# Placing the attention values by TensorE products instead of 24 transfers within SBUF

## The diff under test

The 24 transfers go. The values are multiplied on TensorE by a 0/1 matrix (`repeatI`, one row per key, a one in each column whose row of the chunk belongs to that key), 16 products of 128x32 for each batch, into the bank `pAV`; VectorE copies the bank to `vb` through a mask that keeps each head's own rows. The old `-BIG` pattern for the mask is made of the same matrix by ScalarE. All units of tokens are issued in one row, ahead of `Wo`; context, `Wk` and the small constants move to ScalarE's queue and the mask to SyncE's; unit 0 comes in two transfers. VectorE takes unit 1's layernorm around the keys, and GpSimd no longer clears `vb` and clears only the padding columns of `prob`.

```diff
 
-def key_rows(j, o, par):
-
-    at, end = PAD * j + (2 * o + par) * NK, PAD * j + (2 * o + par + 1) * NK
-    first = chunk_at(j, o, 0)
-    while at < end:
-        stop = min(end, (at // P + 1) * P)
-        yield at // P - first, at % P, at - (end - NK), stop - at
-        at = stop
+def rows_of(j, o, par, n):
+
+    at = np.arange(P) + P * chunk_at(j, o, n) - PAD * j
+    return (at >= (2 * o + par) * NK) & (at < (2 * o + par + 1) * NK)
 
 
...
-        a_in, wq_in, k_in, v_in, cb_in, rest_in, mask_in, sm_in, s8_in, bo_in, wo_in = (
-            sem(n) for n in ("a_in", "wq_in", "k_in", "v_in", "cb_in", "rest_in", "mask_in", "sm_in", "s8_in", "bo_in",
+        a_in, wq_in, k_in, bk_in, v_in, cb_in, rest_in, mask_in, sm_in, s8_in, bo_in, wo_in = (
+            sem(n) for n in ("a_in", "wq_in", "k_in", "bk_in", "v_in", "cb_in", "rest_in", "mask_in", "sm_in", "s8_in", "bo_in",
                              "wo_in"))
         f1_in = [sem(f"f1_in{i}") for i in range(4)]
         f2_in = sem("f2_in")
-        vb_in = sem("vb_in")
+        vsel_p, vb_ok = sem("vsel_p"), sem("vb_ok")
         out_w = sem("out_w")
 
         warm_ok = sem("warm_ok")
...
-        N_VB = sum(1 for j in range(JR) for o in range(C) for par in range(2) for _ in key_rows(j, o, par))
+        N_K, N_V, N_CB, N_REST = 2, 2, 2, 7
         block = ctx.enter_context(nc.Block())
 
         @block.sync
         def _(sp):
             chunks = "(c p) n -> p c n"
-            sp.dma_start(unit(0), x_u[0]).then_inc(x_in[0], 16)
+            for t in range(2):
+                sp.dma_start(xres[:, t, :], x_u[0][:, t, :]).then_inc(x_in[0], 16)
             sp.dma_start(cst[:, :], consts).then_inc(a_in, 16)
-            sp.dma_start(ctx_s[:, :, :], ctxT.rearrange(chunks, c=C)).then_inc(k_in, 16)
-            sp.dma_start(wk_s, WkT.rearrange(chunks, c=C)).then_inc(k_in, 16)
-            sp.dma_start(bk_s[:, :], bk).then_inc(k_in, 16)
             sp.dma_start(unit(1), x_u[1]).then_inc(x_in[1], 16)
+            sp.dma_start(mask_w[0:NK, :].rearrange("k (b q) -> k b q", b=NB),
+                         maskT.rearrange("b k q -> k b q")).then_inc(mask_in, 16)
             sp.dma_start(wv_s, WvT.rearrange(chunks, c=C)).then_inc(v_in, 16)
-            sp.dma_start(bv_s[:, :], bv.partition_broadcast(P)).then_inc(v_in, 16)
-            sp.dma_start(unit(2), x_u[2]).then_inc(x_in[2], 16)
+            sp.dma_start(bv_s[0:NK, :], bv.partition_broadcast(NK)).then_inc(v_in, 16)
             sp.dma_start(bo_s[:, :], bo.partition_broadcast(P)).then_inc(bo_in, 16)
-            sp.wait_ge(v_ok, 1)
-            sp.wait_ge(fill_ok, 1)
-            for j in range(JR):
-                for o in range(C):
-                    for par in range(2):
-                        h = 8 * o + 2 * j + par
-                        for n, row, k0, count in key_rows(j, o, par):
-                            sp.dma_start(vb[row:row + count, :, (2 * j + o) * 2 + n, par * DH:(par + 1) * DH],
-                                         v_sb[k0:k0 + count, :, h * DH:(h + 1) * DH]).then_inc(vb_in, 16)
+            for k in range(2, NU):
+                sp.dma_start(unit(k), x_u[k]).then_inc(x_in[k], 16)
             sp.dma_start(wo_s, WoT.rearrange(chunks, c=C)).then_inc(wo_in, 16)
-            for k in range(3, NU):
-                sp.dma_start(unit(k), x_u[k]).then_inc(x_in[k], 16)
             sp.dma_start(Wb_s[:, :], Wb.partition_broadcast(P)).then_inc(cb_in, 16)
...
             g = nc.gpsimd
-            own.did(g.memset(mask_s[64:P, :], 0.0))
+            own.did(g.memset(mask_s[64:P, 0:Q], 0.0))
             own.settle()
             pool.sem_inc(padfill_ok, 1)
             own.did(g.memset(mhalf[:, :], -0.5))
             own.did(g.memset(mround[:, :], -ROUND))
+            own.did(g.memset(prob.rearrange("p r (j n) -> p (r j) n", j=JR)[:, :, BK:PAD], 0.0))
             own.settle()
+            pool.sem_inc(fill_ok, 1)
+            own.did(g.memset(mask_s[64:P, Q:], 0.0))
+            own.settle()
+            pool.sem_inc(padfill_ok, 1)
 
             def root(n, tiles, counted, count, done):
...
             first_root(0)
-            own.did(g.memset(vb[:, :, :, :], 0.0))
-            own.settle()
-            pool.sem_inc(fill_ok, 1)
-            own.did(g.memset(prob[:, :, :], 0.0))
-            own.settle()
-            pool.sem_inc(fill_ok, 1)
+            first_root(1)
             own.did(g.memset(perm_all[:, :], 0.0))
             own.settle()
...
                 take(("gat", T, c), selT[:, c, :, 8 * T:8 * T + 8], lambda w: w[:, :].rearrange("p (g e) -> p e g", g=8))
 
 
+            act.dma_start(ctx_s[:, :, :], ctxT.rearrange("(c p) n -> p c n", c=C)).then_inc(k_in, 16)
+            act.dma_start(wk_s, WkT.rearrange("(c p) n -> p c n", c=C)).then_inc(k_in, 16)
             act.dma_start(wq_s, WqT.rearrange("(c p) n -> p c n", c=C)).then_inc(wq_in, 16)
+            act.dma_start(bk_s[:, :], bk).then_inc(bk_in, 16)
             act.dma_start(bq_s[:, :], bq).then_inc(wq_in, 16)
-            act.dma_start(neg_f[:, :], negI).then_inc(sm_in, 16)
-            act.dma_start(mask_w[0:NK, :].rearrange("k (b q) -> k b q", b=NB),
-                          maskT.rearrange("b k q -> k b q")).then_inc(mask_in, 16)
+            act.dma_start(rep_s[:, :], repeatI).then_inc(sm_in, 16)
+            turned(0)
             act.wait_ge(sm_in, 16)
-            a.copy(neg_b[:, :], neg_f[:, :]).then_inc(neg_ok, 1)
-            turned(0)
+            a.activation(neg_b[:, :], rep_s[:, 0:BK], ACT.Copy, scale=-BIG).then_inc(neg_ok, 1)
             act.wait_ge(mask_in, 16)
             act.wait_ge(padfill_ok, 1)
             a.copy(mask_s[0:NK, 0:Q], mask_u[0:NK, 0:Q]).then_inc(mask_ok, 1)
             queries(0)
+            act.wait_ge(padfill_ok, 2)
             a.copy(mask_s[0:NK, Q:], mask_u[0:NK, Q:]).then_inc(mask_ok, 1)
             for s in range(NU + 10):
...
                 if T == 0:
-                    dve.wait_ge(fill_ok, 2)
+                    dve.wait_ge(fill_ok, 1)
...
             def first_statistics(u):
-                dve.wait_ge(x_in[u], 16)
+                dve.wait_ge(x_in[u], 16 if u else 32)
                 statistics(2 * u, 2, u % 2, st1)
...
+            def spread_values(b):
+                dve.wait_ge(vsel_p, b + 1)
+                v.tensor_tensor(vb[:, b, :, :].rearrange("p u (m d) -> p (u m) d", d=DH),
+                                pAV[:, :].rearrange("p (n d) -> p n d", d=DH),
+                                headmask.unsqueeze(2).to_broadcast([P, 2 * H, DH]), ALU.mult).then_inc(vb_ok, 1)
+
             first_statistics(0)
             normalize(0)
+            first_statistics(1)
             dve.wait_ge(a_in, 16)
-            dve.wait_ge(k_in, 16 * N_K)
+            dve.wait_ge(bk_in, 16)
             for o in range(C):
                 dve.wait_ge(kproj, o + 1)
                 for par in range(2):
                     v.tensor_scalar(kbd[:, :, o, par * NK:(par + 1) * NK],
                                     pS4[:, o, 0:NB * NK].rearrange("p (b k) -> p b k", b=NB), bk_s[:, o:o + 1],
                                     parity[:, par:par + 1], ALU.add, ALU.mult).then_inc(k_ok, 1)
+            normalize(1)
+            dve.wait_ge(v_in, 16 * N_V)
+            dve.wait_ge(vproj, 1)
+            v.tensor_tensor(v_sb[0:NK, :, :], pAV[0:NK, :].rearrange("p (b d) -> p b d", b=NB),
+                            bv_s[0:NK, :].unsqueeze(1).to_broadcast([NK, NB, D]), ALU.add).then_inc(v_ok, 1)
             own.did(v.tensor_reduce(csum[:, :, :], ctx_s[:, :, :].rearrange("p c (b k) -> p c b k", b=NB), X, ALU.add))
             own.settle()
             for b in range(NB):
                 v.tensor_copy(cb_st[:, :, b, :], csum[:, :, b:b + 1].to_broadcast([P, C, P])).then_inc(cbst_ok, 1)
-            dve.wait_ge(v_in, 16 * N_V)
-            dve.wait_ge(vproj, 1)
-            v.tensor_tensor(v_sb[0:NK, :, :], pAV[0:NK, :].rearrange("p (b d) -> p b d", b=NB),
-                            bv_s[0:NK, :].unsqueeze(1).to_broadcast([NK, NB, D]), ALU.add).then_inc(v_ok, 1)
             for s in range(NU + 9):
                 if 0 <= s - 4 < NU:
                     shift(2 * (s - 4))
-                if 1 <= s < NU:
+                if s == 4:
+                    spread_values(0)
+                if 2 <= s < NU:
...
-                    pe.wait_ge(v_ok, 1)
-                    pe.wait_ge(vb_in, 16 * N_VB)
+                    pe.wait_ge(vb_ok, NB)
...
+
+            def select_values(b):
+
+                pe.wait_ge(v_ok, 1)
+                pe.wait_ge(sm_in, 16)
+                after(pe, vb_ok, b)
+                for j in range(JR):
+                    for o in range(C):
+                        for n in range(2):
+                            at, m = P * chunk_at(j, o, n) % PAD, (2 * j + o) * 2 + n
+                            ins = mm(pAV[:, 32 * m:32 * m + 32], rep_s[0:NK, at:at + P],
```

(45 more changed lines are left out.)

## What the kernel has to compute

```python
Q = (x_q @ Wq.T + bq)        # heads of 16
K = (ctx @ Wk.T + bk)
V = (ctx @ Wv.T + bv)
scores = where(attn_mask, -inf, Q @ K^T * scale)   # 16 heads, 77 keys
A = softmax(scores)
x = x + (A @ V) @ Wo.T + bo
x = x + expert_ffn(layernorm(x))      # 64 experts choose one of 16 tokens per group
x = x + linear_of_tokens_and_mean_context(layernorm(x))
x = x + int8_linear(layernorm(x))
```

## The kernel as it stood

| what | before |
|---|---|
| time, median of 3 runs | 294.79 us |
| time of the profiled execution | 293.89 us |
| its span | 291.8 us |
| PE (TensorE) busy | 226.9 us, 78% |
| DVE (VectorE) busy | 207.0 us, 71% |
| ACT (ScalarE) busy | 137.3 us, 47% |
| POOL (GpSimd) busy | 109.7 us, 38% |
| mean DMA rate over the span | 55 GB/s |

### One profiled run, no edit

How to read it: one execution, slowest core, us unless ns; L and a number is a source line. 1 busy time by engine, 2 the same in 40 slices (tenths; PEclk the granted TensorE clock), 3 DMA queues, 4 the chain that set the end, 5 groups by cost and what they waited for, 6 DMA issues and landing times. The chain is left out here.

```text
span 291.8 us, 5531 instructions
## 1 busy us (share of the span) xinstructions
PE 226.9 (78%) x2054; PEld 171.1 (59%) x2054; DVE 207.0 (71%) x393; ACT 137.3 (47%) x247; POOL 109.7 (38%) x137
## 2 busy tenths in 40 slices
PE   6645015899999999999897776899988999953560
PEld 4533004667777776665655554899966777732330
DVE  2640048999989999999967753137826899996891
ACT  2221004654727556474935656336864555520450
POOL 5740023030302303161566666000004577675293
PEclk9977556999999999999999997999999999998575
DMA  7300074000000000000039950001000000000026
GB/s 205 121 5 10 7 212 126 1 2 0 3 0 2 2 0 4 0 2 0 2 99 393 426 235 1 2 2 38 2 2 0 2 1 1 2 0 0 2 72 216
DMA packets 13298, 16.08 MB, mean 55 GB/s; under 512 B 4799, under 2 KB 11737, under 8 KB 12761
## 3 DMA queue, kind: packets, MB, share of 16 engines
q1 hardware_dynamic: 12548, 15.16, 15.4%
q10 hardware_dynamic: 725, 0.58, 0.6%
HBM read 13.48 MB, written 2.10 MB: 53 GB/s over the span
## 5 line engine op out<-in xcount | busy, mean ns | idle before, releaser
L402 POOL TENSOR_SCALAR var<-mv 128x2 f32<-128x2 f32 x32 | 7.7, 239 | 110.4 <-DVE mv L686 110.4
L515 ACT COPY arena<-pS 128x512 f32<-128x512 f32 (+2 forms) x51 | 26.0, 531 | 41.7 <-PE pS L968 21.4
L683 DVE BATCH_NORM_STATS2 st<-xres 128x6 f32<-128x256 f32 x64 | 24.0, 417 | 25.8 <-DMA xres<-in_x 25.2
L695 DVE TENSOR_SCALAR arena<-xres,mv,rstd 128x256 f32<-128x256 f32 x64 | 32.6, 550 | 8.8 <-POOL rstd L404 6.4
L515 ACT COPY arena<-pW 128x512 f32<-128x512 f32 (+2 forms) x29 | 15.1, 521 | 25.9 <-PE pW L1008 16.2
L730 DVE TENSOR_REDUCE mx<-pS 128x16 f32<-128x1232 f32 x16 | 23.0, 1435 | 3.1 <-PE pS L997 3.0
L404 POOL TENSOR_TENSOR rstd<-var,mhalf 128x2 f32<-128x2 f32 x32 | 23.1, 720 | 2.7
L741 DVE TENSOR_TENSOR arena<-pS,mx 128x1232 f32<-128x1232 f32 x16 | 23.0, 1439 | 0.5 <-DVE cb L824 0.3
L748 DVE TENSOR_REDUCE sm<-arena 128x16 f32<-128x1232 f32 x16 | 22.7, 1417 | 0.0
L541 ACT ACTIVATE arena<-arena 128x1232 f32<-128x1232 f32 x16 | 19.9, 1243 | 1.7 <-DVE arena L741 1.7
L645 ACT COPY arena<-pS 128x512 f32<-128x512 f32 x32 | 17.2, 592 | 7.2 <-PE pS L1218 7.2
(11 more groups left out here) (128 smaller groups left out, 537.1 us busy)
## 6 DMA issues: line engine op xcount, KB each, us to landing
arena<-in_f SPq DMA_DIRECT2D x8, 512.0 KB, 7.5
arena<-in_f SPq DMA_DIRECT2D x4, 1024.0 KB, 13.2
xres<-in_x SPq DMA_DIRECT2D x8, 256.0 KB, 5.1
out<-xres SPq DMA_DIRECT2D x8, 256.0 KB, 2.5
arena<-in_WqT ACTq DMA_DIRECT2D x1, 256.0 KB, 3.8
sel<-in_WkT SPq DMA_DIRECT2D x1, 256.0 KB, 5.0
sel<-in_WvT SPq DMA_DIRECT2D x1, 256.0 KB, 5.4
arena<-in_WoT SPq DMA_DIRECT2D x1, 256.0 KB, 2.9
```

Of the source, the lines that this page charges most:

```text
L515: a.copy(dst, src(wb[k])).then_inc(work_out[k], 1)
L683: own.did(v.bn_stats(st6[:, n, t, :], xres[:, T + t, :]))
L695: ins = v.tensor_scalar(dst(t), xres[:, T + t, :], mv[:, n, t, 0:1], rstd[:, n, t:t + 1], ALU.subtract, ALU.mult)
```

## Forecast, written ahead of the run

The transfers' queue was taken as the bound, leaving VectorE idle 21.92 us. Terms: -21.9 (wait) - 2 (start) + 1.4 (masked copies) + 2.5 (products and their wait) = -20.0 us, giving 274.8 us, range 271 to 280 us.

## Timing with the edit

Faster: a run takes 8.1% less time than it did.

The changed kernel took 272.74 us, the median of four runs (271.54 to 277.72), where the kernel before took 296.44 us in the four runs beside it (294.31 to 298.15). The ratio is 0.919 with a 95% interval of 0.908 to 0.930. The profiled execution took 273.78 us, with a span of 271.6 us, against 293.89 and 291.8 us before. By the medians that is 23.7 us and by the profiled executions 20.1 us; the four times of the kernel before spread over 3.8 us. Some executions of a kernel take over 1.5% more than its fastest at a lower mean clock (here the one of 277.72 us), and in this document the ratios leave them out while the medians do not.

What follows compares the result with a forecast made beforehand.

Steps and rivals of the forecast that it cites:

- Later stages are untouched and move forward as a block: After the pipeline start: all later stages keep their work and simply run earlier; no time of its own in the sum.
- the bound: Pipeline start: the transfers' queue limits; VectorE idles 21.92 us until 40.77 us for unit 3's tokens; saving 21.9 us.
- The change takes the small copies away and sends the tokens ahead: Pipeline start: removing 24 copies and issuing tokens earlier, taken as one step, ends the DVE wait of 21.9 us.
- The idle time is on the path and is paid in full: Pipeline start: any delay is paid in full, since from 60 to 90 us PE is busy 29.75 of 30 us.
- An estimated 2 us from the start: Pipeline start: unit 1's layernorm ahead of the values and a key product not awaiting the bias save 2 us together.
- The mis-sized term: Early scores: 2.5 us charged for the products and the second batch's wait, plus 1.4 us for two masked DVE copies.
- The wait of the second batch's products for the first of these copies: Early scores: second batch waits for the first copy, itself after the first scores' subtraction; within the 2.5 us charge.
- The room for the products: Early stage on PE: busy only 5.37 of 10 us, where the 32 added small products were to go.
- an estimated 4 us: Early stage on PE: length of all 32 added small products, both batches together.
- The way to the other side: Dense stage: TensorE at low clock for 30 us costs about 15 us, 293 us with added products; no separate chance given.

## Review

### Why the prediction was right, and where it was not

The prediction was 274.8 us (271 to 280), and 272.7 us were measured. The direction, the cause of the wait and its size were right. One term was 2.0 us too large, and the step "Later stages are untouched and move forward as a block" missed by 1.7 us in the profiled execution. The two errors have opposite signs, so that the forecast saving of 20.0 us lies so near the 20.1 us between the profiled executions is in part luck. As a ratio the forecast was 0.932 (274.8 / 294.79), just outside the measured interval of 0.908 to 0.930. And one thing that the prediction did not separate had to be learned from the runs.

**The main cause: five token transfers that stood behind 24 small copies in SyncE's order.** SyncE issued the copies from 16.00 to 37.04 us, the tokens of units 3 to 7 followed at 37.64 us, and VectorE sat idle for 21.9 us waiting for them. The prediction called this wait the bound, and the runs show it: with only these five transfers moved ahead in the old kernel, copies and all else kept, the kernel took 273.8 us (ratio 0.925, 0.920 to 0.931), against 272.7 us (0.919, 0.908 to 0.930) for the whole change.

The Trainium skill, "DMA: Bandwidth & Descriptors", section "Anatomy of one DMA — SWDGE (gpsimd) path", says that a semaphore wait is served on the issuing sequencer before dispatch, since DMA engines do not wait on semaphores. The trace of the kernel before agrees for SyncE: the 24 copies begin at 16.00 us, when VectorE has finished the values (15.97 us), and all that follows in SyncE's program comes after them. The same page of the Trainium skill, section "Issuing engines are not separate DMA queues", calls the issue time on the sequencer usually small beside the transfer. Here it differs: 24 issues took 21.04 us, 0.88 us each, for copies of 1.6 to 9.6 KB, while in the kernel before the DMA engines were busy only 9% of the time from 20 to 30 us.

**The products are not what made it faster.** The prediction credited "The change takes the small copies away and sends the tokens ahead" as one step. With the copies put back into the changed kernel in place of the products it took 272.6 us (ratio 0.921, 0.913 to 0.930), and VectorE reached the fifth reduction of scores 0.60 us earlier. The copies' 21 us of issue are hidden there, since TensorE first wants the values at 36.79 us, 2 us after the last copy is issued (14.21 + 20.61 = 34.82 us).

**"The idle time is on the path and is paid in full": right.** From the third reduction of scores on (30.92 against 52.79 us), changed kernel and old kernel run 21.9 us apart, and still do 100 us later (131.45 against 153.33 us).

**An estimated 2 us from the start, by unit 1's layernorm ahead of the values and a key product that no longer waits for the bias: right.** The first reduction of scores came 23.75 us earlier; less the idle time of 21.92 us that is 1.8 us. The first key product started at 6.84 us instead of 8.28 us. Against the old start with the tokens moved alone, the first reduction was 3.1 us earlier (18.68 against 21.82 us); at the fifth, 1.0 us of that is left. The parts of the new start were not run apart.

**The mis-sized term: 2.5 us for the products and their wait, and 1.4 us for the two masked copies, 3.9 us in all.** The lead over the old kernel fell from 23.75 us at the first reduction to 21.87 us at the third, so 1.9 us net.

The masked copies took the 1.4 us (0.68 and 0.69 us). The wait of the second batch's products for the first of these copies did not come: the copy ended at 22.18 us, and TensorE, busy with the second scores until then, began the products at 23.01 us. The room for the products was read from ten microseconds in which TensorE was busy 5.37 us, but 2.6 us of those ten still lay in the gap that the change removes; in the changed kernel TensorE was busy 19.3 of the 20 us from 10 to 30 us. Three more things lie in the 1.9 us.

First, the products were longer than thought: "an estimated 4 us" for both batches were 3.76 us for each, 7.52 us. Each takes a weight load of 128 columns for 32 columns of output; the 32 loads of a batch took 3.65 us, one every 114 ns, and the products went at that pace. The Trainium skill, "TensorE: Matmul & The Clock Gate", section "LDWEIGHTS (loading the stationary operand)", says that a load costs by its columns (about columns / 1.2 in ns, so an estimate of 107 ns for 128) and not by the rows it contracts over. The trace agrees in both: the pace was 114 ns with 77 rows and 128 columns, and single loads of fp32 weights, which are listed as longer than their spacing, took 192 ns with 77 rows and 128 columns, 190 ns with 128 and 128, 147 ns with 77 columns and 109 ns with 32.

Second, from 28 to 30 us, just behind the second products, TensorE's granted clock was 0.50. The transposes and scores ahead of the third reduction took 1.40, 1.23 and 1.34 us where the same work later, at a clock of 1.00, took 0.87, 0.69 and 0.81 us; from this I estimate that 1.6 us of VectorE's 2.09 us of waiting there are the half clock.

Third, something was given back that the prediction did not count: the old kernel resumed after its gap with TensorE at a granted clock of 0.56 (40 to 50 us), where the 16 products of the second scores took 1.41 us and VectorE waited 1.17 us for them; in the changed kernel the same products took 0.81 us at a clock of 1.00 and VectorE did not wait. The reductions there lie 5.06 us apart instead of 5.73, in spite of a bank copy of 0.68 us between them.

**The way to the other side (TensorE at the half clock far into the dense stage, 293 us) did not happen.** Of the 293 us, 274.8 + 15 are 289.8 us, and the rest was not itemised. In the changed kernel the granted clock was 1.00 from 10 to 20 us, 0.86 from 20 to 30 us, 0.97 from 30 to 40 us and 1.00 from there to 130 us. But the clock was a real danger of this design: with the tokens of units 3 to 7 issued behind `Wo` as before, and no copies, unit 3 arrived 3.17 us late, the second group of products ran wholly at 0.50 and took 7.04 us, and the kernel 278.7 us; with each product issued twice, the clock fell within each group, and the kernel took 285.2 us.

**"Later stages are untouched and move forward as a block": missed by 1.7 us in the profiled execution.** Its lead went from 21.9 us to 20.2 us, all of it in the routing stage. There one unbroken row of products took 3.44 us at a granted clock of 0.51 where it took 1.89 us at 1.00 in the kernel before, 1.55 us more. Why the clock was low at that point stays open. It need not be a cost of the change, since two other executions of the same changed kernel took 271.54 and 271.69 us, 2.1 us less than the profiled one's 273.78 us.

### What to carry to other kernels

When an engine waits long for a transfer, look first at what its issuing queue did before it: loads that depend on nothing belong ahead of that queue's first wait, and here moving five transfers alone gave a ratio of 0.925 where the whole change gave 0.919. A slow step that has slack (24 copies, issued in 21 us, their result first used 22 us after their start) can stay; here, replacing it by work on the engine that the pipeline waits for bought nothing that could be measured (272.7 against 272.6 us). When a change does two things, price and test each alone, or the credit goes to the more elaborate one.

### What was not expected of the hardware

TensorE's clock fell from 1.00 to 0.50 with no idle time before it: in the run with each product issued twice it was at 1.00 from 15 to 20 us and from 29 to 33 us, and at 0.53 from 20 to 24 us and 0.50 from 34 to 38 us, PE listed as busy in every microsecond and the work in those stretches, but for their first 0.3 us, products of 77x128 weights with 32 columns, each behind a weight load of its own. In the changed kernel the same is seen in small; TensorE alone, behind its second group of products (23.01 to 26.77 us):

```profile
24.00:26.00 2.00, 2.00 (x20) 1.00 0.00 0
26.00:28.00 2.00, 2.00 (x16) 0.79 0.00 0
28.00:30.00 2.00, 2.00 (x15) 0.50 0.00 0
30.00:32.00 2.00, 2.00 (x27) 0.86 0.00 0
```

There the scores' 16 products took 1.34 us instead of 0.81 us, just ahead of the third reduction. In these runs a TensorE that was listed as fully busy was thus no sign that its clock would stay up. And a small copy from SBUF to SBUF occupied SyncE for 0.88 us (21.04 us / 24), where a 256 KB load of tokens from HBM occupied it for 0.50 us (2.51 us / 5) in the kernel before and 0.74 us (4.42 us / 6) in the changed one.
